# Batch 0's last product made feature-major, with its sum turned to token rows

### What is the reference?

```python
c = moe(x)                      # top-2 experts of cond_8, plus the shared one
h = gelu(c @ W1[sel] + b1[sel]) # 256 -> 512, exact gelu
r = h @ W2[sel] + b2[sel]       # 512 -> 256
out = x + c + 0.3 * (r @ Wo + bo)
```

### What was edited?

For batch 0 the last product has the fold as the stationary operand and 512 tokens as columns (`final_columns`), so its result is feature-major. VectorE adds 0.3 times it to the biased `c` there (`add_y`), and this sum, not `c`, is transposed and moved through DRAM after the product; its rows are added to `x` with the closing products of batch 1 (`add_rows`), and ScalarE's queue issues the stores of batch 0. The copies of batch 0's `c` reorder its columns, so that `bias_c` writes in place. The wait of the second expert's loads on `c_added` goes. Batch 1 keeps `final`, and `flip_c` of its first half stands after four `inner` of VectorE instead of before them.

```diff
@@ -176,10 +177,20 @@
 
         def c_apart(b, t):
             if b == 0:
-                return f_raw[:, t * KH * HALF:(t + 1) * KH * HALF]
+                return kept[:, 2 * t:2 * t + 2, :].rearrange("p a n -> p (a n)")
             if t:
                 return w_raw[:, :, :, :].rearrange("p s a n -> p (s a n)")[:, 2 * KH * HALF:3 * KH * HALF]
             return w_sum[:, :, :].rearrange("p a n -> p (a n)")
+
+        def c_apart_columns(b, t, k):
+            return c_apart(b, t).rearrange("p (q i k n) -> p k i q n", q=GROUPS, k=KH, n=QB)[:, k]
+
+
+        def by_quarters(w):
+            return w.rearrange("p (q i n) -> p i q n", q=GROUPS, n=QB)
+
+        def in_tokens(w):
+            return w.rearrange("p (i q n) -> p i q n", q=GROUPS, n=QB)
 
         def c_rows(b, t):
             return c_apart(b, t).rearrange("p (g i k n) -> p i k g n", g=GROUPS, k=KH, n=QB)
...
@@ -381,7 +393,6 @@
                 if b:
                     for n in range(2):
                         sp.wait_ge(f_split[n], KH * b)
-                    sp.wait_ge(c_added, 4 * b)
                 else:
                     sp.wait_ge(x1_split, 8)
                 k = sp.value_load(rsel[0:1, 0:1], min_val=0, max_val=E - 1)
@@ -442,16 +453,14 @@
                             load_x(1, 0)
                         if C == EXPERT_BEHIND:
                             load_expert(0)
-            turn_rows(0, 1)
-            turn_rows(0, 0)
             load_expert(1)
             for b in range(B):
-                turn_rows(1, 1 - b)
-                for i, q in enumerate((2, 3, 0, 1)):
-                    sp.wait_ge(out_ready, 4 * b + i + 1)
-                    size = 1 if (b, q) == LAST_PIECE else 2
-                    sp.dma_start(out_v[b, :, 2 * q:2 * q + size, :], xo[:, b, 2 * q:2 * q + size, :]
-                                 ).then_inc(out_stored, 16)
+                turn_rows(b, 1)
+                turn_rows(b, 0)
+            for i, q in enumerate(PIECES):
+                sp.wait_ge(out_ready[1], i + 1)
+                size = 1 if (1, q) == LAST_PIECE else 2
+                sp.dma_start(out_v[1, :, 2 * q:2 * q + size, :], xo[:, 1, 2 * q:2 * q + size, :]).then_inc(out_stored, 16)
             sp.wait_ge(out_stored, 16 * (4 * B + 1))
 
         @block.gpsimd
@@ -526,7 +535,9 @@
 
             def copy_c(b, t):
                 sc.wait_ge(down_done, h_no[b, STEPS - 1, IT - 1, t] + 1)
-                sc.activation(c_all(b)[:, t, 0, :], acc[:, t, 0, :], ACT.Copy).then_inc(c_copied[0], 1)
+                c, source = c_all(b)[:, t, 0, :], acc[:, t, 0, :]
+                sc.activation(c if b else by_quarters(c), source if b else in_tokens(source), ACT.Copy
+                              ).then_inc(c_copied[0], 1)
 
             def round_c(b, t, k):
                 for n in range(KH):
@@ -555,13 +566,9 @@
             def bias_c(b, t):
                 sc.wait_ge(c_bias_done, b + 1)
                 sc.wait_ge(c_split, KH * (2 * b + 2 - t))
-                if b == 0 and t:
-                    sc.wait_ge(w2_turned, KH)
-                elif b == 0:
-                    sc.wait_ge(f_split[0], KH)
-                apart = c_apart(b, t).rearrange("p (q i k n) -> p k i q n", q=GROUPS, k=KH, n=QB)
                 for k in range(KH):
-                    sc.activation(apart[:, k], c_all(b)[:, t, k, :].rearrange("p (i q n) -> p i q n", q=GROUPS, n=QB), ACT.Identity,
+                    c = c_all(b)[:, t, k, :]
+                    sc.activation(c_apart_columns(b, t, k) if b else c, in_tokens(c) if b else c, ACT.Identity,
                                   bias=c_bias[:, k:k + 1]).then_inc(c_biased, 1)
 
             def router_gelu(b, source):
@@ -747,7 +754,10 @@
                     round_f(1, 3)
                     bias_c(1, 1)
                     bias_c(1, 0)
-            sc.wait_ge(out_ready, 4 * B + 1)
+            for i, q in enumerate(PIECES):
+                sc.wait_ge(out_ready[0], i + 1)
+                sc.dma_start(out_v[0, :, 2 * q:2 * q + 2, :], xo[:, 0, 2 * q:2 * q + 2, :]).then_inc(out_stored, 16)
+            sc.wait_ge(out_ready[1], len(PIECES) + 1)
             sc.dma_start(out_v[B - 1, :, 3:4, :], xo[:, B - 1, 3:4, :]).then_inc(out_stored, 16)
 
         @block.vector
...
@@ -957,25 +966,39 @@
                 ve.wait_ge(wo_q_loaded, 16 * KH * GROUPS)
                 ve.transpose(wo_t[:, :], wo_q[:, :]).then_inc(wo_turned, 1)
 
-            def flip_c(b, t, k):
-                ve.wait_ge(c_biased, KH * (2 * b + 2 - t))
-                cols = slice(k * HALF, (k + 1) * HALF)
-                ve.transpose(c_blocks(b, t)[:, cols], c_apart(b, t)[:, cols]).then_inc(c_flipped, 1)
-
-            def add_moe(b, u):
-                for i in range(2):
-                    q = 2 * (1 - u) + i
-                    if b == 0 and u == 0:
-                        for n in range(TH):
-                            ve.wait_ge(x_tile_loaded[n], 16)
-                    else:
-                        ve.wait_ge(x_loaded[1 - u], 16 * (b + u))
-                    ve.wait_ge(c_rows_loaded[1 - u], ROWS * (b + 1))
-                    for n in range(2):
-                        last = ve.tensor_tensor(xo[:, b, 2 * q + n, :].rearrange("p (k g n) -> p k g n", k=KH, n=QB),
-                                                c_rows(b, 1 - u)[:, 2 * i + n],
-                                                xo[:, b, 2 * q + n, :].rearrange("p (k g n) -> p k g n", k=KH, n=QB), ALU.add)
-                    last.then_inc(c_added, 1)
+            def flip_c(b, t):
+                if b:
+                    ve.wait_ge(c_biased, KH * (2 * b + 2 - t))
+                else:
+                    ve.wait_ge(y_done, KH * (2 - t))
+                for k in range(KH):
+                    cols = slice(k * HALF, (k + 1) * HALF)
+                    ve.transpose(c_blocks(b, t)[:, cols], c_apart(b, t)[:, cols]).then_inc(c_flipped, 1)
+
+            def add_rows(b, u, i):
+
+                q = 2 * (1 - u) + i
+                if b == 0 and u == 0:
+                    for n in range(TH):
+                        ve.wait_ge(x_tile_loaded[n], 16)
+                else:
+                    ve.wait_ge(x_loaded[1 - u], 16 * (b + u))
+                ve.wait_ge(c_rows_loaded[1 - u], ROWS * (b + 1))
+                for n in range(2):
+                    last = ve.tensor_tensor(xo[:, b, 2 * q + n, :].rearrange("p (k g n) -> p k g n", k=KH, n=QB),
+                                            c_rows(b, 1 - u)[:, 2 * i + n],
+                                            xo[:, b, 2 * q + n, :].rearrange("p (k g n) -> p k g n", k=KH, n=QB), ALU.add)
+                last.then_inc(c_added if b else out_ready[0], 1)
+
+            def add_y(i):
+
+                t, m = 1 - i // 2, i % 2
+                ve.wait_ge(sum_done, i + 1)
+                ve.wait_ge(c_biased, KH * (2 - t))
+                ve.scalar_tensor_tensor(c_apart(0, t).rearrange("p (a k n) -> p k a n", k=KH, n=QB)[:, m],
+                                        turn[:, i, :].rearrange("p (a n) -> p a n", n=QB), MIX,
+                                        c_all(0)[:, t, m, :].rearrange("p (a n) -> p a n", n=QB), ALU.mult, ALU.add
+                                        ).then_inc(y_done, 1)
 
             def bias(b, m):
 
...
@@ -1146,17 +1169,13 @@
                                      fold_of(xT_hi, b)[:, 2 * i:2 * i + 2, :].bitcast(fp32), ALU.subtract
                                      ).then_inc(fold_split, 1)
                 if b:
-                    flip_c(1, 0, 0)
-                    flip_c(1, 0, 1)
+                    flip_c(1, 0)
                 inner(1, 2)
                 inner(1, 3)
-                if b:
-                    add_moe(1, 0)
-                else:
+                if b == 0:
                     rest_moe(1, 1, 0)
                     rest_moe(1, 1, 1)
-                add_out(0)
-                if b == 0:
+                    add_y(0)
                     rest_f(1, 0)
                     rest_f(1, 1)
                     turn_w2(1, 0)
@@ -1165,17 +1184,26 @@
                     rest_moe(1, 0, 1)
                     bias(1, 0)
                     bias(1, 1)
-                add_out(1)
-                if b:
-                    add_moe(1, 1)
-                else:
+                    add_y(1)
                     rest_f(1, 2)
                     rest_f(1, 3)
-                add_out(2)
-                add_out(3)
-                if b == 0:
-                    flip_c(1, 1, 0)
-                    flip_c(1, 1, 1)
+                    add_y(2)
+                    add_y(3)
+                    flip_c(0, 1)
+                    flip_c(0, 0)
+                else:
+                    add_rows(1, 0, 0)
+                    add_rows(1, 0, 1)
+                    add_out(0)
+                    add_rows(0, 0, 0)
+                    add_rows(0, 0, 1)
+                    add_out(1)
+                    add_rows(1, 1, 0)
+                    add_rows(1, 1, 1)
```

(49 more changed lines are left out.)

### Where does the old version spend its time?

How to read it: one execution, slowest core, us unless ns; L and a number is a source line. 1 busy time by engine, 2 the same in 40 slices (tenths; PEclk the granted TensorE clock), 3 DMA queues, 4 the chain that set the end, 5 groups by cost and what they waited for, 6 DMA issues and landing times.

```text
span 426.8 us, 6485 instructions
## 1 busy us (share of the span) xinstructions
PE 422.4 (99%) x1979; PEld 350.5 (82%) x1979; DVE 364.0 (85%) x633; ACT 297.1 (70%) x531; POOL 11.5 (3%) x22
## 2 busy tenths in 40 slices
PE   8999999999999999999999999999999999999997
PEld 5888888888888888888888787888888888889897
DVE  4987889999898999879889888898989997689883
ACT  5566686677878777776787978778788775676530
POOL 2800000000000000000000000000000000000000
PEclk9999999999999999999999999999999999999999
DMA  8522831211111121111112012611111002205253
GB/s 246 165 71 60 180 107 49 76 49 52 50 52 48 50 76 44 55 50 55 45 50 75 26 49 84 144 57 51 51 49 49 2 35 89 75 0 112 98 174 125
DMA packets 47409, 31.76 MB, mean 74 GB/s; under 512 B 20272, under 2 KB 45616, under 8 KB 47376
## 3 DMA queue, kind: packets, MB, share of 16 engines
q1 hardware_dynamic: 46288, 30.29, 24.5%
q0 software_dynamic: 512, 0.66, 0.7%
q10 hardware_dynamic: 576, 0.40, 0.3%
HBM read 27.15 MB, written 4.19 MB: 73 GB/s over the span
## 4 chain that ended last, share of the span: by engine, by line
PE 98%; ACT 1%; issue 0%; DVE 0%; ACTq 0%
PE turn L1185 63%; PE acc L1185 32%; PE acc L1393 1%; PE acc L1355 1%; ACT L576 1%; ACT turn L640 0%; PE turn L1376 0%; ACT h_hi L631 0%; ACT xT_hi L676 0%; PE turn L1381 0%; PE turn L1377 0%; PE turn L1384 0%; PE turn L1388 0%; PE turn L1385 0%; DVE xo L1121 0%
## 5 line engine op out<-in xcount | busy, mean ns | idle before, releaser
L1185 PE MATMUL turn<-xT_hi,w_lo 128*128 128x512 f32 (+1 forms) x368 | 140.3, 381 | 0.2 <-ACT turn L640 0.2
L1185 PE MATMUL turn<-xT_hi,w_hi 128*128 128x512 f32 (+1 forms) x368 | 139.8, 380 | 0.0
L1185 PE MATMUL turn<-xT_lo,w_hi 128*128 128x512 f32 (+1 forms) x368 | 139.8, 380 | 0.0
L631 ACT ACTIVATE h_hi<-h 128x512 fp32r<-128x512 f32 x96 | 60.3, 628 | 44.1 <-DVE h L860 44.1
L870 DVE TENSOR_TENSOR h_lo<-h,h_hi 128x512 fp32r<-128x512 f32 x96 | 66.8, 696 | 19.1 <-ACT h_hi L631 17.4
L1185 PEld LDWEIGHTS turn<-xT_hi,w_lo 128*128 128x128 f32 x368 | 69.2, 188 | 14.3 <-ACT turn L640 1.3
L1185 PEld LDWEIGHTS turn<-xT_hi,w_hi 128*128 128x128 f32 x368 | 69.2, 188 | 13.2
L1185 PEld LDWEIGHTS turn<-xT_lo,w_hi 128*128 128x128 f32 x368 | 69.2, 188 | 12.9
L1185 PE MATMUL acc<-h_hi,w_lo 128*128 128x512 f32 x192 | 75.0, 391 | 0.0
L1185 PE MATMUL acc<-h_hi,w_hi 128*128 128x512 f32 x192 | 74.7, 389 | 0.0
L1185 PE MATMUL acc<-h_lo,w_hi 128*128 128x512 f32 x192 | 74.7, 389 | 0.0
(11 more groups left out here) (166 smaller groups left out, 467.5 us busy)
## 6 DMA issues: line engine op xcount, KB each, us to landing
w_raw<-n_L_cond_skill_gate_dram SPq DMA_DIRECT2D x16, 256.0 KB, 3.0
w_raw<-in_L_cond_skill_up_dram SPq DMA_DIRECT2D x16, 256.0 KB, 2.8
w_raw<-n_L_cond_skill_down_dram SPq DMA_DIRECT2D x16, 256.0 KB, 2.7
w_raw<-_L_cond_shared_down_dram SPq DMA_DIRECT2D x8, 256.0 KB, 2.7
w_raw<-_L_cond_shared_gate_dram SPq DMA_DIRECT2D x7, 256.0 KB, 2.9
w_raw<-in_L_cond_shared_up_dram SPq DMA_DIRECT2D x7, 256.0 KB, 2.9
out_dram<-xo SPq DMA_DIRECT2D x7, 256.0 KB, 3.0
xo<-in_x_dram SPq DMA_DIRECT2D x3, 512.0 KB, 5.3
```

Source lines behind the costliest of these rows:

```text
L631: sc.activation(h_hi[:, m % RING, :], h32[:, m % 2, :], ACT.Copy).then_inc(h_hi_done, 1)
L1185: ins = pe.matmul(o, l, r, start=start and i == 0, stop=stop and i == len(passes) - 1, skip_group_check=True)
```

### How fast was the old version?

| what | value |
|---|---|
| median of 3 runs | 429.14 us |
| the profiled execution's own time | 428.68 us |
| its span, first to last instruction | 426.8 us |
| TensorE (PE) busy | 422.4 us, 99% of the span |
| VectorE (DVE) busy | 364.0 us, 85% |
| ScalarE (ACT) busy | 297.1 us, 70% |
| granted TensorE clock, mean | 0.999 |
| TensorE's share of the chain that ended last | 98% |

### What happened to the run time?

The kernel needs nearly the same time, 0.39% more.

The changed kernel takes 430.81 us (median of 6 runs, 430.68 to 431.05) against 429.04 us of the kernel before on the same chip: a ratio of 1.0039, 95% interval 1.0029 to 1.0049, slower by 1.77 us in the medians.

A forecast was written before the change was run, and what follows sets the result against it. TensorE was taken to bound the stage, its chain of waits being 98% of the span. From 429.1 us, 0.5 us less for TensorE's passes and 0.2 us more for the final store gave 428.8 us, range 427.6 to 430.3.

The forecast's parts named there:

- TensorE's term: Batch 0's last product: 48 passes of 512 columns, 11.0 us, for 96 of 256, 11.5 us; 0.5 us less.
- VectorE's two more transposes: After batch 0's product, four transposes for two: 1.3 us more, beside the path, results wanted some 11 us later.
- The step that failed: Batch 0's sums with x, 2.8 us, fit between last products; VectorE's last operation still waits for TensorE, 0.5 us earlier.
- the final store: Batch 0's last 256 KB store, perhaps 2 us ahead on ScalarE's queue, delays the final 128 KB store 0.2 us.
- The rival that came near: Batch 0's late rows delay VectorE's end about 1 us, final store another 1: 430.6 us; slower by over 0.3%: 0.19.

### Why was the prediction wrong?

Forecast were 428.8 us (427.6 to 430.3) and no measurable change; 430.81 us and a kernel slower by 0.39% (0.29% to 0.49%) were measured, outside the range.

**The main cause.** Batch 0's sum goes through DRAM after its last product, so 2 MB of stores and loads that were moved during batch 1's experts now stand directly ahead of, and beside, batch 1's own trips. Batch 1's rows come late, and the sums that need them, not TensorE, set the end. In the changed kernel VectorE waited 3.14 us for the first rows of batch 1 and 0.89 us for the second. With batch 0's trips left out and all else kept, the kernel took 427.95 us, a ratio of 0.9975 to the kernel before, where the changed one has 1.0039: the trips cost 0.64%, about 2.7 us. With the trips kept but issued from GpSimd's queue it had 1.0017. So about a third of the cost (0.22% of 0.64%, each ratio uncertain by 0.1%) goes when the trips leave SyncE's queue. The rest stays on GpSimd's, since the transfers meet on the DMA engines: from 411 to 415 us these had a mean busy share of 1.02 to 1.10, against 0.51 to 0.69 without batch 0's trips, and a store of batch 1 took 4.2 us to land, against 2.0 us.

**A part of it that was not isolated.** In the changed kernel's profile the store that batch 1's last rows waited for took 4.67 us, and in its last 1.6 us only about one DMA engine of 16 was at work, after a 16 KB packet of instructions had held one engine for 1.3 us. These 1.6 us are about as much as the 1.45 us by which VectorE ended later; so, as an estimate from this one execution, the changed kernel without this delay would have been about as fast as the one before. With GpSimd's queue the packet came after the slow store had landed, so that the third above need not be the place in the queue alone. No run separates the two.

**Right: TensorE's term.** The forecast was 0.5 us less for 48 passes of 512 columns in place of 96 of 256, 11.0 us for 11.5. The 48 took 10.88 us, and TensorE began the kernel's last pass 0.54 us earlier. Without the trips this shows in the time: the profiled executions differ by 0.6 us (428.09 and 428.68). The medians there (427.95 and 428.94) differ by 1.0 us; the traces don't explain the other 0.4.

**Right: VectorE's two more transposes.** They were said to cost nothing, being far ahead of what needs their successors. They took 2.48 us instead of 1.30, and TensorE's passes kept their pace: from the first pass of batch 1's products to the last it took 25.20 us, before 25.23.

**The step that failed.** The forecast said that batch 0's sums fit between the last products, and that VectorE's last operation still waits for TensorE. That took the rows to be there when wanted. VectorE's time was added up, but not the queue's: a turn holds SyncE's queue for about 3.9 us when it is alone (2.1 us from store to load, 1.75 us to issue four loads), and four now stand in line from 399.7 us on. At that price they would have been issued by about 415.2 us, in time for the sums; they were by 419.5. It was not asked what a store costs right behind 512 KB of loads. It measured 2.93, 2.96 and 4.67 us instead of 2.08, with about 1.6 us of the last under the one late DMA engine. In place of waiting for TensorE, VectorE's last operations ended 1.45 us later than before.

**Mis-sized: the final store.** 0.2 us was put down for batch 0's stores in front of it; in the changed kernel it landed in 2.5 us instead of 1.7. The last of batch 0's stores was taken to be 2 us ahead and was 0.66 us ahead. That too followed from the late rows: without the trips, with the same stores on the same queue, it was 1.87 us ahead, and the final store landed in 1.7 us.

**The rival that came near.** Late rows of batch 0 and a delayed final store, at 430.6 us, were named as the strongest way to a slower kernel; slower by over 0.3% had a chance of 0.19. The time was nearly right, in part by luck: the rows that held VectorE up were those of batch 1, behind batch 0's.

VectorE's order is at most a lesser cause. With batch 0's sums put first alone, the kernel took 430.08 us, about 0.6 us less by the ratios (1.0026 for 1.0039), which is not clear of noise: batch 0's stores then ran beside batch 1's last trip, whose rows came 0.8 us later still. With that order and GpSimd's queue together it took 429.06 us, as much as the kernel before. How the cost on a foreign queue divides between bandwidth and latency is open, and no foreign queue but GpSimd's was tried.

### What carries over to other kernels?

When work moves from a stage with little DMA traffic to one that has a chain of store, wait and load of its own, add up the queue's time as you do an engine's: each trip's time alone, times the trips now in line, and more for each store right behind loads. Such a chain needs slack besides, since it also pays for whatever holds up one of the DMA engines: here 1.6 us in one profile. A faster product is worth nothing while its results still have a slower way to go; ask what will end last once it is faster. Moving transfers to another queue, here GpSimd's, takes away the place in line, not the meeting on the DMA engines.

### What did the runs show of the hardware?

The time to landing of a 256 KB store depended on what had been issued just ahead of it on its queue: 2.1 us with its queue empty, in the changed kernel 2.9 to 3.0 us right behind four loads of 128 KB (4.7 us in one case, where for the last 1.6 us only about one of the 16 DMA engines was at work), and 2.0 us again where the store came 1.2 us after the last such load was issued and batch 0's trips were left out. Another queue did not shield it. Beside batch 0's trips on GpSimd's queue, the load that waits for SyncE's store was issued 2.68 us after it with SyncE's queue empty (2.85 us in the run with VectorE's order changed too), instead of 2.1. A later store there took 4.2 us, issued 0.5 us after its own queue's loads, which landed in 4.4 us (median) instead of 2.8; how this divides between the loads just ahead and the other queue's transfers was not measured.
